# Three reorderings in a macaron transformer layer: the last rows of the first feed-forward, two stage turns, and two copies inside each unit of the attention

**Trace summary.** How to read it: one execution, slowest core, us unless ns; L and a number is a source line. 1 busy time by engine, 2 the same in 40 slices (tenths; PEclk the granted TensorE clock), 3 DMA queues, 4 the chain that set the end, 5 groups by cost and what they waited for, 6 DMA issues and landing times.

```text
span 1477.4 us, 24070 instructions
## 1 busy us (share of the span) xinstructions
PE 1406.6 (95%) x8164; PEld 1216.4 (82%) x8164; DVE 1007.6 (68%) x2207; ACT 904.3 (61%) x1826; POOL 927.3 (63%) x818
## 2 busy tenths in 40 slices
PE   6999999699999999999999999999999988999998
PEld 4778888578888888888888888888888877878886
DVE  6776776767666766666666666766676687775665
ACT  4544444577767766777777767776776664544433
POOL 3656354477776777777767776777677752754443
PEclk9999999899999999999999999999999999999999
DMA  4000001000000000000000000000000030000000
GB/s 168 1 1 1 1 1 51 22 8 2 22 1 8 22 2 8 22 2 8 21 3 8 1 22 8 1 23 1 8 9 1 1 111 1 0 15 1 15 15 15
DMA packets 11415, 23.29 MB, mean 16 GB/s; under 512 B 928, under 2 KB 5024, under 8 KB 11168
## 3 DMA queue, kind: packets, MB, share of 16 engines
q1 hardware_dynamic: 11296, 21.78, 4.4%
HBM read 19.68 MB, written 2.10 MB: 15 GB/s over the span
## 4 chain that ended last, share of the span: by engine, by line
PE 67%; DVE 11%; ACT 11%; issue 7%; POOL 3%; DMA 0%; DVEq 0%; ACTq 0%; POOLq 0%
PE ps L1545 20%; PE ps L1547 19%; PE ps L1546 19%; PE ps L1942 6%; DVE before_l L346 2%; ACT swapped L915 2%; ACT swapped L916 2%; ACT own_h L939 2%; ACT before_h L939 2%; ACT probs L965 1%; DVE own_l L346 1%; DVE ps L1427 1%; POOL um_l L346 1%; POOL hid_l L346 1%; DVE v_l L346 1%
## 5 line engine op out<-in xcount | busy, mean ns | idle before, releaser
L707 POOL TENSOR_SCALAR probs<-probs,inv_sum 128x128 f32<-128x128 f32 (+7 forms) x256 | 197.7, 775 | 211.2 <-DVE inv_sum L1412 211.1
L965 ACT ACTIVATE probs<-ps,neg_max 128x128 f32<-128x128 f32 (+7 forms) x256 | 189.6, 741 | 149.3 <-DVE neg_max L1427 149.2
L1427 DVE CUSTOM_DVE_ANT_0 ps<-ps,causal 128x128 f32<-128x128 f32 (+7 forms) x256 | 194.9, 761 | 123.7 <-PE ps L1547 123.4
L346 POOL TENSOR_TENSOR hid_l<-hid,hid_h 128x512 fp32r<-128x512 f32 x80 | 109.4, 1369 | 188.6 <-ACT hid_h L810 188.6
L691 POOL TENSOR_TENSOR rot_sin<-swapped,rope 128x512 f32<-128x512 f32 x128 | 165.0, 1289 | 57.0 <-ACT swapped L916 56.8
L1942 PE MATMUL ps<-ident,probs 128*128 128x128 f32 x1152 | 170.7, 275 | 21.0 <-DVE before_l L346 17.0
L697 POOL TENSOR_TENSOR rot<-rot,rot_sin 128x512 f32<-128x512 f32 x124 | 159.9, 1290 | 17.8
L1942 PEld LDWEIGHTS ps<-ident,probs 128*128 128x128 f32 x1152 | 131.5, 141 | 43.2 <-issue 22.2
L1545 PE MATMUL ps<-k_h,q_h 128*128 128x384 f32 (+5 forms) x384 | 151.4, 394 | 3.6 <-issue 3.6
L346 DVE TENSOR_TENSOR own_l<-ps,own_h 128x128 fp32r<-128x128 f32 (+3 forms) x256 | 123.9, 484 | 40.7 <-ACT own_h L939 40.7
L346 DVE TENSOR_TENSOR before_l<-ps,before_h 128x512 fp32r<-128x512 f32 x128 | 88.0, 687 | 80.9 <-ACT before_h L939 80.6
(11 more groups left out here) (202 smaller groups left out, 4407.5 us busy)
## 6 DMA issues: line engine op xcount, KB each, us to landing
w_raw<-attn_w SPq DMA_DIRECT2D x32, 256.0 KB, 2.8
w_in<-ffn_w SPq DMA_DIRECT2D x12, 576.0 KB, 9.0
x_sb<-x_in SPq DMA_DIRECT2D x4, 512.0 KB, 5.6
out<-x_sb SPq DMA_DIRECT2D x3, 512.0 KB, 3.2
rope<-rope_w SPq DMA_DIRECT2D x1, 1024.0 KB, 7.0
w_in<-ffn_w SPq DMA_DIRECT2D x2, 264.0 KB, 4.1
expand_raw<-expand_w SPq DMA_DIRECT2D x2, 256.0 KB, 5.1
out<-x_sb SPq DMA_DIRECT2D x2, 256.0 KB, 2.1
```

What stands on the lines that cost most here:

```text
L346: return eng.tensor_tensor(dst, src, high.bitcast(F32), ALU.subtract)
L707: pool.tensor_scalar(probs[s % 4][:, 0:n], probs[s % 4][:, 0:n], inv_sum[:, s % 4:s % 4 + 1], 1.0, ALU.mult, ALU.mult).then_inc(probs_read ...
L965: act.activation(probs[t % 4][:, 0:a * n].rearrange("p (a n) -> p a n", a=a), view, ACT.Exp, bias=neg_max[:, t % 4:t % 4 + 1], scale=-1.0, ...
L1427: dve.tensor_tensor_reduce(out=view, in0=view, in1=causal[:, SEQ - a * n:].rearrange("p (a n) -> p a n", a=a), scale=-SCALE, scalar=HUGE, ...
```

**Starting point.**

| what | before |
|---|---|
| median of 3 runs | 1478.05 us (1477.44 to 1480.19) |
| the profiled execution's own time | 1479.14 us |
| its span | 1477.4 us |
| TensorE matmul busy | 1406.6 us (95%) |
| VectorE busy | 1007.6 us (68%) |
| ScalarE busy | 904.3 us (61%) |
| GpSimd busy | 927.3 us (63%) |
| chain of waits that ended last | PE 67%, DVE 11%, ACT 11%, issue 7%, POOL 3% |
| turn from the first feed-forward to the attention | about 260 to 300 us of the span |
| turn from the attention to the second feed-forward | about 1190 to 1250 us of the span |

**Task.**

```python
x = L0_attn_x                                    # [2, 1024, 256] float32
x = x + 0.5 * ffn(layernorm(x), ...)             # 8 experts, top 2, rank 16, hidden 704
x = x + attn(layernorm(x), wq, wk, wv, wo)       # 16 heads of 128, rotary, causal
x = x + 0.5 * ffn(layernorm(x), ...)             # the same weights again

# attn
q = rope(einsum('bsd,dnh->bsnh', x, wq)) / sqrt(128)
k = rope(einsum('bsd,dnh->bsnh', x, wk))
v = einsum('bsd,dnh->bsnh', x, wv)
probs = softmax(where(causal, q @ k.T, -1e30))
return einsum('bqnh,nhd->bqd', probs @ v, wo)

# ffn: mixed = sum over experts e of c_e * silu(base_up + lora_up_e) * (base_gate + lora_gate_e)
return mixed @ w_down.T + lora_down
```

**Change tried.** Four things change. (1) The statistics, the normalised rows and the transposes of the first feed-forward's last 512 rows, which stood in the attention's steps 0 to 3, stand in its steps 3 to 9: they have SBUF of their own in place of `probs[3]`, and their transposes go through PSUM banks 6 and 3 in place of 6 and 1. The query and key projection that reads these rows waits for them at step 12. (2) In the turn into the attention the swaps, rotations, residual updates and values are in another order on all engines, and the first values go through other banks. (3) In the turn into the second feed-forward, statistics of its last rows move into the attention's drain steps 39 and 40, the transposes of these rows stand behind the first up projection in place of before it, and mask products are reordered. (4) In every unit of the attention, ScalarE's swap of the projection of step 6 stands in step 7, behind the copies of the turned probabilities, where it stood at the end of step 6, and the copies of the values of step 1 stand in step 2 behind the copies of the turned probabilities.

```diff
-FIRST_MASK_BANK, FIRST_SPREAD_BANKS = [OUT0, OUT0], [[OUT1, OUT0, OUT1, OUT0], [D2, OUT0, D2, OUT0]]
-LN_BANKS = [[(U, G), (D1, D2), (D1, D2), (S0, S1)], [(G, S1), (OUT1, G), (OUT1, D1), (S0, S1)]]
+FIRST_MASK_BANK, FIRST_SPREAD_BANKS = [OUT0, OUT0], [[OUT1, OUT0, OUT1, OUT0], [D2, D2, OUT0, D2]]
+LN_BANKS = [[(U, G), (D1, D2), (D1, D2), (S0, S1)], [(G, S1), (OUT1, G), (OUT1, D1), (D1, D2)]]
-FIRST_VALUES = [D1, D2, S1]
-LAST_ROWS_BANKS = (OUT0, G)
+FIRST_SIDE_BANK = G
+FIRST_VALUES = [D2, S1, OUT0]
+LAST_ROWS_BANKS = (OUT0, S1)
+LAST_STATS_AT, LAST_NORM_AT, LAST_TURN_AT = [3, 4], 5, (6, 8)
+LATE_SWAP_AT = (1, 7)
+LATE_VALUES_AT = 2
-STATS_AT = [20, 21, 27, 28, 36, 37]
+STATS_AT = [20, 21, 27, 28, 36, 37, 39, 40]
...
+            sbuf(st, "before_rows", [P, FFN_COLS + 10752])
+            xn_last = sbuf(st, "xn_last", [P, CT, D])
-        xn_last = probs[3][:].rearrange("p (a d) -> p a d", a=CT)
...
# ScalarE, attention
-                    before = side_work(p, t - 1, first, last) if t % SEQ_TILES == 1 else None
-                    if before and before[0] == "proj":
-                        swap_halves(before[2], misc_bank(t - 1))
+                    before = side_work(p, t - 1, first, last) if t > 0 else None
+                    if before and before[0] == "proj" and t % SEQ_TILES in LATE_SWAP_AT and not (first and t == 1):
+                        swap_halves(before[2], side_bank(t - 1, first))
+                    if before and before[0] == "v" and t % SEQ_TILES == LATE_VALUES_AT:
+                        value_high(before[2], before[1], before[3], misc_bank(t - 1))
...
-                    if side and side[0] == "v":
+                    if side and side[0] == "v" and (t + 1) % SEQ_TILES != LATE_VALUES_AT:
                         value_high(side[2], side[1], side[3], misc_bank(t))
...
-                    if first and t == 2:
-                        layer_norm_high(2 * CHUNKS - 1, CHUNKS - 1, LAST_ROWS_BANKS)
-                    if side and side[0] == "proj" and t % SEQ_TILES != 0:
-                        swap_halves(side[2], misc_bank(t))
+                    if side and side[0] == "proj" and (t + 1) % SEQ_TILES not in LATE_SWAP_AT:
+                        swap_halves(side[2], misc_bank(t))
+                    for kt, at in enumerate(LAST_TURN_AT):
+                        if first and t == at + 1:
+                            layer_norm_high(2 * CHUNKS - 1, CHUNKS - 1, LAST_ROWS_BANKS, [kt])
...
# VectorE, into the attention
+            def last_rows(t):
+                n, c = 2 * CHUNKS - 1, CHUNKS - 1
+                for half, at in enumerate(LAST_STATS_AT):
+                    if t == at:
...
+                        for tt in (2 * half, 2 * half + 1):
+                            tile_stats(c, tt, 0, tt == CT - 1)
+                        if half == 1:
+                            aggregate(n, 0)
+                if t == LAST_NORM_AT:
+                    layer_norm(n, c, dst=xn_last)
+                for kt, at in enumerate(LAST_TURN_AT):
+                    if t == at + 1:
+                        layer_norm_low(n, c, LAST_ROWS_BANKS, [kt])
...
-            dve.wait_ge(x_updated, 2 * CHUNKS)
-            dve.nop(nofuse=True)
-            layer_norm_stats(2 * CHUNKS - 1, CHUNKS - 1)
-            rope_sum(2, 2)
-
             take_maximum(0, 0)
-            layer_norm(2 * CHUNKS - 1, CHUNKS - 1, dst=xn_last)
+            update_x(CHUNKS - 1, CHUNKS - 1)
+            rope_cos(3, 3, FIRST_PROJECTIONS[3])
             attention(0, True, False)
...
# TensorE, second feed-forward
-                if c == 0 and m == 0:
+                if f == 0 and c == 0 and m == 0:
                     pe.wait_ge(um_raw, 4 * g + 4)
-                    layer_norm(2 * CHUNKS * f + 3, xn_of(3, f), LN_BANKS[f][3])
+                    layer_norm(3, xn_of(3, f), LN_BANKS[f][3])
...
                         lora(U, g, m, AT_LORA_UP, UM_UP).then_inc(up_done, 1)
+                        if f == 1 and c == 0 and m == 0:
+                            pe.wait_ge(spread_kept, 4 * g + 4)
+                            layer_norm(2 * CHUNKS + 3, xn_of(3, f), LN_BANKS[f][3])
...
# TensorE, attention
                 for t in range(STEPS + (DRAIN_STEPS if last else 0)):
+                    if first and t == 0:
+                        side(p, t, first, last)
                     if t < STEPS:
                         scores(p, t, first)
-                    side(p, t, first, last)
-                    if first and t == 0:
+                    if not (first and t == 0):
+                        side(p, t, first, last)
+                    if first and t < 2:
 
                         pe.wait_ge(wa_ready["v"], 1)
-                        for k, bank in enumerate(FIRST_VALUES):
-                            values(k, 0, k, bank)
-                    if first and t == 1:
-                        layer_norm(2 * CHUNKS - 1, xn_last, LAST_ROWS_BANKS)
-                        bank_user[G] = "norm", KT * 2 * CHUNKS - 1
+                        for k in ((0,), (1, 2))[t]:
+                            values(k, 0, k, FIRST_VALUES[k])
+                    if first and t == LAST_TURN_AT[1]:
+
+                        pe.wait_ge(exp_done, t)
+                        layer_norm(2 * CHUNKS - 1, xn_last, LAST_ROWS_BANKS, [1])
...
+                    if first and t == LAST_TURN_AT[0]:
+                        bank_free(LAST_ROWS_BANKS[0])
+                        layer_norm(2 * CHUNKS - 1, xn_last, LAST_ROWS_BANKS, [0])
```

More of the change, by code:

```diff
@@ L249, in build @@
             inv_sum = sbuf(st, "inv_sum", [P, 4])
+        with ExitStack() as st:
+            sbuf(st, "before_rows", [P, FFN_COLS + 10752])
+            xn_last = sbuf(st, "xn_last", [P, CT, D])
         x_loaded = [sem(f"x_loaded{c}") for c in range(CHUNKS)]
@@ L476, in misc_bank, with side_bank @@
             return MISC_BANKS[t % SEQ_TILES] if t < STEPS else DRAIN_BANK
+        def side_bank(t, first):
+            return FIRST_SIDE_BANK if first and t == 0 else misc_bank(t)
         def rotation_to_end(p, t, first, last):
@@ L679, in ffn @@
                     split_ffn(f, 2)
-                um_low_part(CHUNKS * f, UM_UP_STEP)
                 if f == 1:
                     layer_norm(2 * CHUNKS + 3, 1)
+                um_low_part(CHUNKS * f, UM_UP_STEP)
                 um_low_part(CHUNKS * f, UM_GATE_STEP)
@@ L708, in attention @@
                                            ALU.mult, ALU.mult).then_inc(probs_ready, 1)
-                    turn = rotation_to_end(p, t, first, last)
+                    behind = 1 if t % SEQ_TILES == 1 or (first and t == 3) else 0
+                    passed = t % SEQ_TILES == 0 or (first and t == 2)
+                    turn = rotation_to_end(p, 2 if first and t == 3 else t, first, last) if not (first and t == 2) else None
                     if turn:
                         rope_low_part(pool, turn[2], turn[1], turn[3])
-                    behind = 1 if t % SEQ_TILES == 1 else 0
-                    side = side_work(p, t - behind, first, last) if t % SEQ_TILES != 0 else None
+                    side = side_work(p, t - behind, first, last) if not passed else None
                     if side and side[0] == "proj":
@@ L717, in attention @@
                         rope_sum(side[2], side[3])
+                    if first and t == LAST_NORM_AT:
+                        layer_norm(2 * CHUNKS - 1)
                     if last:
@@ L733, in _ @@
                 rope_sin(k, k // 2)
-                if k == 2:
-                    layer_norm(2 * CHUNKS - 1)
             attention(0, True, False)
@@ L779, in first_setup @@
                     layer_norm_high(2 * CHUNKS + 2, 2, LN_BANKS[f][2])
+                    um_high_part(g, UM_UP)
+                    for e in (EX_D, EX_C1, EX_C2):
+                        keep_spread(g, e, banks)
+                    um_high_part(g, UM_UP_STEP)
+                    um_high_part(g, UM_GATE)
+                    return
                 keep_spread(g, EX_D, banks)
@@ L830, in ffn_chunk @@
                     silu(g, m, 0)
+                    if f == 1 and c == 0 and m == 0:
+                        um_high_part(g, UM_GATE_STEP)
                     if c == 0 and m == 0:
@@ L870, in ffn_chunk @@
                     act.activation(table_scratch[:], minus_half[:, 0:1], ACT.Exp)
+                    swap_halves(1, FIRST_PROJECTIONS[1])
+                    dm_high_part(g)
                     rope_high(0, 0, 0)
-                    swap_halves(1, FIRST_PROJECTIONS[1])
-                if not ahead and f == 0:
-                    dm_high_part(g)
                 if not ahead and f == 1:
@@ L912, in swap_halves @@
             def swap_halves(index, bank):
-                act.wait_ge(proj_cos, index + 1)
+                if index == 0:
+                    act.wait_ge(proj_done, 1)
+                else:
+                    act.wait_ge(proj_cos, index + 1)
                 need(act, proj_sin, index)
@@ L941, in attention @@
```

(114 more changed lines are left out.)

2 lines of the change are left out of this document (removed).

**Estimate beforehand.** The prediction took TensorE to bound the kernel, its matmuls busy for 1406.6 of 1477.4 us. Gains of 15 + 7 + 3 = 25 us (1.7%) gave 1453 us, range 1445 to 1467 us.

**Effect.** Faster: a run takes 2.4% less time than it did.

| what | before | after |
|---|---|---|
| median | 1478.16 us (1477.44 to 1480.19, 4 runs) | 1443.66 us (1441.86 to 1443.93, 4 runs) |
| ratio after/before | | 0.9762, 95% interval 0.9745 to 0.9779 |
| span of the profiled execution | 1477.4 us | 1442.1 us |
| TensorE matmul busy | 1406.6 us | 1393.2 us |
| span less matmul busy | 70.8 us | 48.9 us |

The change takes 34.5 us off the median. Of the 35.3 us by which the span fell, 13.4 us are matmul *busy* time, though there are 8164 matmuls in both kernels.

A forecast was written before the change was run, and what follows sets the result against it.

The forecast's parts named there:

- The units: Attention, 330 to 1180 us: TensorE waits 20.5 us for copies; 15 us gained, the rest may return as GpSimd waits.
- The first turn, into the attention: Turn into the attention: TensorE's 3.62 us pause goes, moved work returns in steps 3 to 9; 7 us gained.
- The clock: Turn into the attention, 280 to 290 us: granted clock 0.91, its gain included in that turn's 7 us.
- The second turn, into the second feed-forward: Turn into the second feed-forward: the 3.7 us wait for the last normalised rows goes; 3 us gained.
- The way to a slower time: Later swaps hold up GpSimd's rotation, scores wait 0.7 us in some 30 units; about 10 us lost, 1488 us; chance 0.05.

**Why the prediction was wrong in size and right in direction.**

The prediction was 1453 us, range 1445 to 1467 us; measured were 1443.66 us. Direction and mechanism held: in the attention's units, copies that TensorE waited for stood behind copies that nobody waited for. **The main cause of the outcome** is the reordering inside the units. With the swap of step 6 moved alone the kernel took 1455.44 us, 23.4 us less than before; with the values of step 1 moved alone 1471.01 us, 7.9 us less; with only the two turns and the last rows changed 1474.96 us, 3.9 us less. So 31.3 of some 35 us come from two copies that change places.

- *The units: "I take 15 of the 20.5 us as gained; the rest may return as waits for GpSimd."* 20.5 us is the idle time that TensorE's rows show for the two waits. This term was mis-sized, and it is the step that failed: it measured 31 us. Two things were wrong in it. Nothing returned: between 362 and 1120 us the changed kernel's matmuls are busy 757.91 of 758 us. And 20.5 us was taken for the most that could be won ("a reordering can only take back its idle time"), while a wait costs more than its idle time. Ahead of a wait the kernel before had 0.68 us from one matmul's start to the next, the changed kernel at the same place 0.12 us; the row showed 0.41 us. The difference is lost overlap, booked as busy time. Over 39 waits between 366 and 1150 us it makes 24.7 us of 18.4 us. Over the same units the lead, by which an exponential starts earlier than in the kernel before, grew by 28.7 us (4.34 to 33.02). About 4 us of it lie in distances between matmuls that shrank without a row of idle time; what held them wasn't traced.
- *The first turn, into the attention, "I take 7 us, clock included".* Too large: 2.0 us are left at step 10 of the attention's first pair (a step is one tile of 128 queries). The first half was right. The 3.62 us pause, which ended as the last rows' transposes left the bank that step 4's scores need, went, and the kernel was 7.5 us ahead at step 5. That moved work returns was said, but not sized. The longest wait for GpSimd's normalised probabilities grew from 1.8 to 3.9 us and all of them from 3.3 to 6.1 us, as GpSimd waits for a rotation on VectorE and then runs two rotation operations of its own first; half of the 3.62 us was lost again there. VectorE stood 3.46 us ahead of the moved normalisation, waiting for an operation (the inverse deviation, `rstd`) that GpSimd had in a late place, and TensorE 2.34 us behind that. With this operation a step earlier the lead at step 10 was 4.37 us and the kernel took 1442.01 us. The moved transposes now hold TensorE from 295.90 to 296.61 us and from 303.04 to 303.82 us; what they would cost elsewhere was not measured.
- *The clock.* Over the first turn, 260 to 310 us, it was granted at 0.90 before and 0.93 after, so little came back there. Its low stretches moved: from 0.83 to 1.00 between 265 and 275 us, from 1.00 to 0.85 between 275 and 285 us, from 0.75 to 0.83 between 290 and 300 us, where the new waits leave 5.76 us of matmul work. With the GpSimd operation moved up that last window had 7.23 us of work and a clock of 1.00. The window from 265 to 275 us says nothing of the change: in three kernels whose instructions are the same up to there (before, the swap moved alone, the values moved alone) it was 0.83, 0.66 and 1.00. In the units it was 1.00 in both kernels and has no part in the 31 us.
- *The second turn, into the second feed-forward: the 3.7 us wait for the last normalised rows goes, "I take 3 us".* Right in size, with luck in it: the lead grew from 32.0 us at the last exponential to 35.3 us at the end. The wait fell from 3.65 to 0.93 us, but other waits came up, and all of them together fell only from 4.7 to 3.7 us. Most of the gain is the clock, which the prediction had in the first turn only: behind the old wait it was granted at 0.50, its lower level of 1.2 GHz, between 1252 and 1257 us, and 18 transposes and matmuls took 6.0 us in place of an estimated 3.2 us. At the same place it was 1.00 in the changed kernel. In each of the three kernels with the old turn it was 0.50 behind this wait, and in each of the three with the new turn 1.00.
- *Not foreseen* was one wait of 1.46 us in the last pair, where an output product uses the bank of the values that are now copied a step later.
- *The way to a slower time, later swaps that hold up the rotation on GpSimd,* didn't come: in the units GpSimd's waits for swapped fell from 37.6 us (28 times, 330 to 1150 us) to 17.1 us (21 times, 330 to 1130 us).

The two errors went opposite ways and in part hid each other: 16 us too little in the units (15 against 31.3), 6 us too much in the turns (10 against 3.9).

**What to carry to other kernels.**

Where one engine is at 95% and the others at 60 to 70%, look at the order of the copies on the others: put what the full engine waits for ahead of what nobody waits for, even where the wait shows only 0.4 us, if it comes once in each of 32 units. Price such a wait by the distance between the starts of the matmuls around it and not by the idle time of its row; here a wait cost 1.3 to 1.6 times what its row showed. When work is moved out of a turn, move with it every small operation on another engine that it waits for, since an in-order engine that waits early holds all that stands behind it. And where a longer pause goes, look at the granted clock behind it before the gain is put down to the pause: in the second turn the clock gave more than the waits.

**What the runs showed of the hardware.**

A matmul's busy time isn't a fixed cost. The 8164 matmuls were busy for 1406.6 us before and 1393.2 us after. Most of it is the lost overlap around the waits: in the units, where the clock was 1.00 in both, the lead grew by 28.7 us for 18.4 us of idle time, which leaves some 10 us of the 13.4. The rest lies in the turns, where the granted clock differs.

TensorE's clock was at its lower level behind the 3.65 us pause of the second turn in the kernel before, and at full speed in the changed kernel, where the longest pause of that stretch is 0.93 us. At the lower level a matmul of 128x512 starts 0.43 us after the one before it, at full speed 0.23 us.

The same four normalisations of 128x256 on VectorE took 1.38 us in the changed kernel, where GpSimd was idle behind rstd, 2.35 us in the kernel before, and 3.42 us in the run with rstd a step earlier, where they started 0.5 us after GpSimd's rstd ended (288.61 plus 1.02 us) and ran beside its rotation. The Trainium skill (GPSIMD Engine Reference, Specifications) says that GpSimd's SBUF interfaces are shared with VectorE's instructions in a 2-port perf mode or with two SBUF inputs. The three durations fit it, and so does one place in the kernel before with two SBUF inputs on VectorE: `k_l` took 1.76 us there at 264.93 us (0.68 us at 278.25 us, where GpSimd was idle), beside a `rot_sin` on GpSimd that took 1.75 us (1.3 us elsewhere). But no run here holds GpSimd still with all else equal, so that is argued and not shown. If it holds, it is why part of what the earlier rstd won was lost again.
